# Two-layer adaptive-norm transformer: the three late norms applied by ScalarE, the second layer's norm batch by batch, its attention unrolled

## The chip, the cores and the metric

One NeuronCore of one Trainium2 chip runs the whole program. The metric is the device time of one execution in microseconds (us), as a median of several runs. TensorE's granted clock has two levels here, written as a share: 0.5 is 1.2 GHz, 1.0 is 2.4 GHz.

## The reference

Input `x` has 4 batches of 512 tokens of 128 features. Two layers follow each other; each modulates with six vectors `sa, ca, ga, sb, cb, gb` per batch, made from a conditioning row.

```
h = layernorm(x) * (1 + ca) + sa
x = x + ga * attention(h)
h = layernorm(x) * (1 + cb) + sb
x = x + gb * experts(h)
```

Layer 0 has softmax attention with relative positions (16 heads of 8) and 14 experts, of which each token takes the best one. Layer 1 has linear attention and 8 experts:

```
q = (elu(q) + 1 + 1e-4) / sqrt(8);  k = elu(k) + 1 + 1e-4
num = q . cumsum(k v);  den = q . cumsum(k) + 1e-4
y = layernorm((num / den) @ Wout.T + bout) * gamma + beta
```

`elu(t) + 1` is `max(t + 1, exp(min(t, 0)))`. So there are five layer norms; the program numbers them 0 to 4, and the change is about the last four.

## The kernel before, in words

Tokens lie 128 to a tile, 16 tiles, 4 to a batch. `x_tok` holds the residual stream with a token on each partition, `x_norm` is a buffer of the same size. Every engine has its own program, written in order by hand; semaphores join them. Names of tiles in the profile are those of the memory they lie in: `x_tok` and the features `feat` lie in `q`, the values `v_one`, the copy `v_cur` and the running `state` in `rel_v`, masked weights `a_m` in `ring`.

A norm goes so: VectorE (DVE) takes statistics of each tile (`stats_of`, L538), aggregates all 16 (`norm_stats`, L546), ScalarE (ACT) takes the root (`deviation`, L1020), DVE the reciprocal, and then DVE applies the norm to each tile.

- Norms 1 and 4 are those ahead of the experts (`modulate`, L769 and L773): DVE applies them together with the modulation by rows, two operations a tile, eight a batch. The results are stored to DRAM for the gathers, turned by TensorE (PE, `turn4`, L1193), copied by ACT to `h_all`, and used by PE for the router's logits (`route`, L1381), the next batch's turn before this batch's logits.
- Norm 2 stands between layer 0's experts and layer 1's attention. GpSimd (POOL) gathers the experts' results a tile at a time (L499); `combine(0)` on DVE gates and adds them and takes the statistics batch by batch. Only when the fourth batch is there does `norm(2)` aggregate all 16 tiles and apply the norm (L554). PE turns the batches, ACT scales them into `h_all` (L1029), PE makes the values (`values_of`, L1364), and waits for all four batches before the first; DVE adds the bias into `v_one` (L931).
- Layer 1's attention runs two batches at a time, in a hardware loop of two turns on each engine (`Fori`). A turn copies its half of the values to `v_cur`, clears `state`, makes four projections on PE (q and k of two batches, L1489), takes the minimum on DVE (L952), the exponential on ACT (L1158), then on DVE the maximum (L955) and the small constant (L958, L960). PE turns the two k features, and eight steps follow (L1483, L1504, L1513, L1519), whose last is closed by ACT's copy (L1167), a turn on PE and the division on DVE (`normalize`, L967 to L971). `nth` gives the semaphore count of a named step, plus the count of a whole turn times the loop's register.
- Norm 3 closes that attention: statistics, root, and 16 operations on DVE (L554); PE turns the batches, ACT scales them into the two halves of `yT` (L1180), PE turns them back (`back`) and DVE adds them to `x_tok` (`residual`, L753).

Of the kernel before, what the change touches and what calls it, by code (L numbers as in the profile page):

```python
# [34 lines left out]
P = 128  # L35
# [52 lines left out]
def slot_of(g):  # L88
# [6 lines left out]
PE1 = (QK + ["turn0", "turn1", "a0"]  # L95
       + [e for s in STEPS for e in [f"out{s}"] + ([f"sum{s}"] if s // 2 < CT - 1 else []) + ([f"a{s + 1}"] if s + 1 in STEPS else []) + [f"t{s}"]])
AT_STEPS = [[f"den{s}", f"rden{s}", f"at{s}"] for s in STEPS]
DVE1 = (["v", "zero"] + [f"min{w}" for w in QK] + [f"{e}{w}" for w in QK for e in ("max", "fin")]
        + [e for s in STEPS for e in [f"m{n}_{s}" for n in range(3)] + (AT_STEPS[s - 1] if s else [])
           + ([f"state{s}"] if s // 2 < CT - 1 else [])] + AT_STEPS[-1])  # L100
ACT1 = [f"exp{w}" for w in QK] + ["ktok0", "ktok1"] + [e for s in STEPS for e in (f"raw{s}", f"out{s}")]
POOL1 = ["q0", "q1"] + [e for s in STEPS for e in [f"m{s}"] + ([f"q{s + 2}"] if s + 2 in STEPS else [])]
# [9 lines left out]
def nth(steps, name, turn=0):  # L112

    return turn * len(steps) + steps.index(name) + 1
# [7 lines left out]
def adaln_kernel(nc: bass.Bass, t: dict, out: bass.AP):  # L122
    with ExitStack() as ctx:
# [80 lines left out]

        bqk1 = sb("bqk1", [P, 2])
        den = sb("den", [P, 2, H])
# [44 lines left out]
        v_cur = later[:, n_one:n_one + 2 * CT * H * VW].rearrange("p (u c h f) -> p u c h f", u=2, c=CT, f=VW)  # L251

        state = later[:, n_one + 2 * CT * H * VW:n_one + 2 * CT * H * VW + 2 * H * 32].rearrange("p (u h f) -> p u h f", u=2, f=32)
# [43 lines left out]
        ln_mv, ln_std, ln_norm, ln_turn, ln_h = sem("mean_var_ready"), sem("std_ready"), sem("norm_ready"), sem("norm_turned"), sem("h_ready")  # L297
        v_proj, v_done = sem("values_projected"), sem("values_ready")
# [41 lines left out]
        def lanes_of_prep(i):  # L340

            return 0 if i < HQ else 1 + (i - NPREP) // HQ

# [96 lines left out]
        def _(pool):  # L440
# [64 lines left out]
            with pool.Fori(0, B // 2) as k:  # L505
# [21 lines left out]
        def _(dve):  # L527
# [13 lines left out]
            def norm_stats(m, src, done=False):  # L541
# [6 lines left out]
                dve.wait_ge(ln_mv, m)  # L548

            def norm_apply(m, src):  # L550
                dve.wait_ge(ln_std, m)
                link(dve.reciprocal(rstd[:, :], std[:, :]))
                for c in range(NT):
                    ins = dve.tensor_scalar(x_norm[:, c, :], src[:, c, :], mean_var[:, c, 0:1], rstd[:, c:c + 1],  # L554
                                            ALU.subtract, ALU.mult)
                    if c % CT == CT - 1:
                        ins.then_inc(ln_norm, 1)
# [631 lines left out]
        def _(pe):  # L1189
# [277 lines left out]
            with pe.Fori(0, B // 2) as k:  # L1467
# [26 lines left out]
                for s in STEPS:  # L1494
# [26 lines left out]
                    if s + 1 in STEPS:  # L1521
                        weights(s + 1)
# [93 lines left out]
```

## Time and profile before

| what | value |
|---|---|
| median of three runs | 886.02 us (882.87 to 887.28) |
| the profiled execution | 886.8 us, of which the span is 885.0 us |
| mean granted TensorE clock | 0.907 |
| busy: PE, DVE, ACT, POOL | 714.8, 543.1, 401.2, 281.2 us |
| chain that ended last, by engine | PE 69%, DVE 14%, DMA 5%, POOL 5%, issue 4%, ACT 2% |

The span runs from the first to the last instruction; the rest of the execution's time lies around it. The first 510 us are layer 0's attention, in which PE is busy nearly throughout. Norm 1 and the router fill about 513 to 552, layer 0's experts 552 to 627 with the gathers at the end, norm 2 and the values 627 to 645, the two turns of layer 1's attention 645 to 739, norms 3 and 4 and the router 739 to 794, its experts the rest.

A line of the timeline gives the start, the time it took, engine, line, operation, tiles and count, and in brackets how long the engine had been idle and what it waited for. A chain line gives start, time and what ran. Times of both views are from the span's start.

### The profile page before, as it was taken

The numbers are of one execution on the slowest core, as the hardware profiler recorded it, in microseconds if no ns is written. First come the engines' busy times: TensorE is split into PE (matmuls) and PEld (weight loads), VectorE is DVE, ScalarE is ACT, GpSimd is POOL, SyncE is SP. The second block draws the span as 40 slices with busy tenths as digits, with TensorE's granted clock in tenths as the row PEclk, the third lists the DMA queues.
The fourth block names the chain that finished last, engine by engine and source line by source line (L and its number), as shares of the span: only waits on it lengthen the run. The fifth ranks groups of instructions, "written<-read, shape, count | busy, mean of one in ns | idle before, by whom it ended". The sixth has DMA issues, their size and how long they took to land.

```text
span 885.0 us, 22213 instructions
## 1 busy us (share of the span) xinstructions
PE 714.8 (81%) x8869; PEld 508.1 (57%) x8869; DVE 543.1 (61%) x1273; ACT 401.2 (45%) x951; POOL 281.2 (32%) x260
## 2 busy tenths in 40 slices
PE   4789999999999999999999852781379696517992
PEld 2356666666666666666666641661246365517992
DVE  5646666657666676666766587233566666762554
ACT  3736666656656555666566321341222322203441
POOL 0033333333333333333332000745225251005741
PEclk9989999999999999999999975896589899657996
DMA  8300003000030100303000220781000003108753
GB/s 317 99 7 2 1 3 97 11 18 1 3 96 2 26 2 3 97 2 91 2 3 2 89 104 5 192 140 48 16 1 2 0 0 120 48 14 269 239 156 107
DMA packets 35582, 53.94 MB, mean 61 GB/s; under 512 B 8304, under 2 KB 26736, under 8 KB 35104
## 3 DMA queue, kind: packets, MB, share of 16 engines
q1 hardware_dynamic: 27824, 43.99, 16.5%
q0 software_dynamic: 2912, 5.97, 3.3%
q10 hardware_dynamic: 4752, 2.64, 1.0%
q8 instruction: 69, 1.13, 0.5%
q14 instruction: 25, 0.20, 0.1%
HBM read 36.60 MB, written 7.60 MB: 50 GB/s over the span
## 4 chain that ended last, share of the span: by engine, by line
PE 69%; DVE 14%; DMA 5%; POOL 5%; issue 4%; ACT 2%; SPq 1%; DVEq 0%; ACTq 0%; POOLq 0%
PE banks L1193 16%; PE banks L1252 13%; PE banks L1259 7%; PE banks L1307 6%; PE banks L1288 6%; POOL rel_v L476 3%; PE banks L1414 3%; PE banks L1411 2%; PE banks L1424 2%; PE banks L1483 2%; PE banks L1513 2%; PE banks L1504 2%; PE banks L1226 2%; DMA rel_v<-tokens,tok_of 2%; POOL x_norm L499 2%
## 5 line engine op out<-in xcount | busy, mean ns | idle before, releaser
L656 DVE TENSOR_REDUCE neg_max<-banks 128x1 f32<-128x512 f32 x256 | 175.5, 686 | 151.8 <-PE banks L1259 151.5
L1060 ACT ACTIVATE probs<-banks,neg_max 128x512 f32<-128x512 f32 x256 | 176.1, 688 | 168.8 <-DVE neg_max L656 168.8
L454 POOL TENSOR_TENSOR qst<-q,cst_h 128x512 f16<-128x512 f16 x64 | 66.5, 1039 | 284.1 <-PE banks L1259 279.7
L1193 PE MATMUL banks<-cst,probs 128*128 128x128 f32 x1024 | 137.4, 273 | 6.2 <-DVE ring L651 3.3
L1252 PE MATMUL banks<-rel_k,q2st 128*128 128x512 f16 x512 | 133.6, 384 | 8.4 <-POOL q2st L458 8.4
L1193 PEld LDWEIGHTS banks<-cst,probs 128*128 128x128 f32 x1024 | 119.3, 141 | 36.0 <-issue 9.6
L458 POOL TENSOR_TENSOR q2st<-q,cst_h 128x512 f16<-128x512 f16 x64 | 87.8, 1372 | 18.8 <-DMA q<-q 18.8
L476 POOL DMA_INDIRECT rel_v<-tokens,tok_of x52 | 49.7, 956 | 136.5 <-DVE tok_of L857 62.4
L651 DVE COPY ring<-banks 128x512 f32<-128x512 f32 x128 | 87.1, 681 | 1.9 <-PE banks L1193 1.8
L1067 ACT COPY ring<-banks 128x512 f32<-128x512 f32 x128 | 74.2, 580 | 12.4 <-PE banks L1193 12.4
L1259 PE MATMUL banks<-k,qst 128*32 128x512 f16 x1024 | 78.8, 385 | 0.0
L1288 PE MATMUL banks<-ring,rel_v 128*16 128x128 f32 x2048 | 78.1, 273 | 0.3 <-DVE ring L651 0.3
L1252 PEld LDWEIGHTS banks<-rel_k,q2st 128*128 128x128 f16 x512 | 39.7, 98 | 66.8 <-issue 36.0
L1193 PE MATMUL banks<-cst,x_norm 128*128 128x128 f32 x96 | 23.6, 407 | 62.3 <-DVE x_norm L554 38.5
L1288 PEld LDWEIGHTS banks<-ring,rel_v 128*16 128x16 f32 x2048 | 54.4, 97 | 28.7 <-issue 0.9
L1307 PE MATMUL banks<-ring,v_all 128*32 128x128 f32 x2048 | 67.0, 273 | 0.0
L1307 PEld LDWEIGHTS banks<-ring,v_all 128*32 128x32 f32 x2048 | 56.7, 110 | 0.5 <-issue 0.3
L1193 PEld LDWEIGHTS banks<-cst,x_norm 128*128 128x128 f32 x96 | 17.0, 214 | 67.2 <-DVE x_norm L554 40.7
L1060 ACT ACTIVATION_READ_ACCUMULATOR probs<-banks,neg_max 128x1 f32 x256 | 49.6, 194 | 0.0
L1414 PE MATMUL banks<-k,ring 128*128 128x128 f32 x300 | 45.0, 287 | 0.5 <-DVE k L887 0.3
L893 DVE SCALAR_TENSOR_TENSOR q<-banks,ring,q 128x128 f32<-128x128 f32 x92 | 25.9, 345 | 31.6 <-ACT q L1117 31.6
L1117 ACT ACTIVATE q<-banks,ring 128x128 f32<-128x128 f32 x92 | 26.3, 368 | 34.0 <-PE banks L1414 34.0
(200 smaller groups left out, 982.2 us busy)
## 6 DMA issues: line engine op xcount, KB each, us to landing
ring<-in_experts_dram SPq DMA_DIRECT2D x23, 516.0 KB
q<-q SPq DMA_DIRECT2D x32, 256.0 KB
ring<-in_experts_dram SPq DMA_DIRECT2D x29, 129.0 KB
rel_v<-in_rel_v_dram SPq DMA_DIRECT2D x1, 3584.0 KB, 16.1
tokens<-x_norm SPq DMA_DIRECT2D x8, 256.0 KB, 2.3
rel_v<-in_w_dram SPq DMA_DIRECT2D x1, 2048.0 KB, 7.6
results_by_expert<-k ACTq DMA_DIRECT2D x29, 64.0 KB, 4.2
ring<-in_w_dram SPq DMA_DIRECT2D x1, 1792.0 KB, 6.8
```

Source lines behind the costliest of these rows:

```text
L458: pool.tensor_tensor(q2st[:, u], q2[:, lb % 2, :, :, lanes].rearrange("p h x l -> p x l h"), bc(m_query.unsqueeze(1).unsqueeze(3), shape), ...
L476: pool.indirect_dma_start(out=x_row[n][:, j, :], out_offset=None, in_=x_rows, in_offset=bass.IndirectOffsetOnAxis(ap=tok_of[:, j:j + 1], a ...
L651: dve.tensor_copy(p_t[:, slot_of(group_at(s)), :, b, :], W[2 + k % 2].rearrange("p (c m) -> p c m", c=CT)).then_inc(kept_dve, 1)
L656: dve.tensor_reduce(neg_max[:, n % 4:n % 4 + 1], scores_bank(n), AX.X, ALU.max, negate=True).then_inc(max_ready, 1)
L1060: act.activation(probs[:, n % 4, :], scores_bank(n), ACT.Exp, bias=neg_max[:, n % 4:n % 4 + 1], accum_out=row_sum[:, b, g:g + 1]).then_inc ...
L1067: act.copy(p_t[:, slot_of(group_at(s)), :, b, :], W[2 + k % 2].rearrange("p (c m) -> p c m", c=CT)).then_inc(kept_act, 1)
L1193: ins = pe.transpose(dst[:, P * c:P * c + P], src(c), ident[:, :])
L1252: pe.matmul(scores_bank(n), q2st[:, u, HQ * b:HQ * b + HQ].rearrange("p q l h -> p (q l h)"), rel_k[:, half, XW - L - QG * g:XW - QG * g], ...
L1259: ins = pe.matmul(scores_bank(n)[32 * q:32 * q + 32, :], qst[:, s % 2, HQ * b + q].rearrange("p l h -> p (l h)"), k4[:, b, q, :], start=Fa ...
L1288: ins = pe.matmul(W[7][32 * pair:32 * pair + 2 * DK, P * (g % UG):P * (g % UG) + P], rel_v[:, y:y + 2, :].rearrange("p y d -> p (y d)"), c ...
L1307: ins = pe.matmul(W[4][32 * q:32 * q + 32, P * b:P * b + P], v_all[:, CT * b + c, 32 * q:32 * q + 32], p_t[:, lo:lo + UG, c, b, 32 * q:32 ...
L1414: ins = pe.matmul(W[2 * (j % 2)][:, P * f:P * f + P], w1[:, u, P * f:P * f + P], xT[:, j % 2, :], start=True, stop=True)
```

## The change

Norms 1 to 4 are written as `rstd * x + shift`, with `shift = -mean * rstd` made by DVE (`norm_scales`), and applied by ACT as an Identity with scale and bias per partition (`normed`), one instruction a tile. For norms 1 and 4 DVE then does the modulation in two operations a batch, on 512 columns each, and ACT's order is two batches' norm, then the third batch's norm, the copy of the first turned batch, the fourth's norm, and the other copies. For norm 3 ACT applies all 16 tiles before it scales the first turned batch. Norm 2 goes batch by batch inside `combine`: aggregate, root, reciprocal, shift, `normed`, turn, modulation, values. DVE keeps the values of a batch behind the next batch's shift.

The loop over halves is written out in full. `v_cur` is gone. The features split the minimum and exponential otherwise: ACT takes `Relu(-t)` from PSUM and then `exp(-that)`, where DVE had taken `min(t, 0)`. The second half's projections and the clearing of its state are written ahead of the closing turn and division of the first half.

```diff
+            def norm_scales(m):
+                dve.wait_ge(ln_std, norm_turn(m))
                 link(dve.reciprocal(rstd[:, :], std[:, :]))
-                for c in range(NT):
-                    ins = dve.tensor_scalar(x_norm[:, c, :], src[:, c, :], mean_var[:, c, 0:1], rstd[:, c:c + 1],
-                                            ALU.subtract, ALU.mult)
...
+                dve.scalar_tensor_tensor(shift[:, :], mean_var[:, :, 0], -1.0, rstd[:, :], ALU.mult, ALU.mult).then_inc(sc_ready, 1)
...
                 norm_stats(m, x_tok, True)
...
+                norm_scales(m)
                 for c in range(B):
-                    for i in tiles:
-                        ins = dve.scalar_tensor_tensor(x_norm[:, i, :], x_tok[:, i, :], mean_var[:, i, 0:1], mod_row[:, n, c, 1, :],
-                                                       ALU.subtract, ALU.mult)
...
+                    xs = x_norm[:, CT * c:CT * c + CT, :]
+                    dve.wait_ge(sc_normed, B * n + c + 1)
+                    link(dve.tensor_tensor(xs, xs, bc(mod_row[:, n, c, 1, :].unsqueeze(1), [P, CT, D]), ALU.mult))
+                    dve.tensor_tensor(xs, xs, bc(mod_row[:, n, c, 0, :].unsqueeze(1), [P, CT, D]), ALU.add).then_inc(x_modded, 1)
...
+            def batch_norm(c):
+                four = slice(CT * c, CT * c + CT)
+                stats_of(x_tok, c)
...
+                for i in range(CT * c, CT * c + CT):
+                    ins = dve.bn_aggr(mean_var[:, i, :], stats[:, i, :])
+                ins.then_inc(b_mv, 1)
+                dve.wait_ge(b_std, c + 1)
+                link(dve.reciprocal(rstd[:, four], std[:, four]))
+                dve.scalar_tensor_tensor(shift[:, four], mean_var[:, four, 0], -1.0, rstd[:, four], ALU.mult, ALU.mult).then_inc(sc_ready, 1)
...
                     if n == 0:
                         dve.wait_ge(x_added, c + 1)
-                        stats_of(x_tok, c)
+                        batch_norm(c)
+                        if c:
+                            keep_values(c - 1)
...
+            def normed(src, c, signal):
+                for i in range(CT * c, CT * c + CT):
+                    ins = act.activation(x_norm[:, i, :], src[:, i, :], ACT.Identity, scale=rstd[:, i:i + 1], bias=shift[:, i:i + 1])
+                ins.then_inc(signal, 1)
...
-            with act.Fori(0, B // 2) as k:
+            for k in HALVES:
...
                 for i, w in enumerate(QK):
-                    act.wait_ge(v1, nth(DVE1, f"min{w}", k))
-                    done(act.activation(feat[:, i, :], feat[:, i, :], ACT.Exp))
+                    act.wait_ge(p1, nth(PE1, w, k))
+                    done(act.activation(feat[:, i, :], W[i], ACT.Relu, scale=-1.0, bias=bqk_less[:, i % 2:i % 2 + 1]))
+                    act.wait_ge(a1, nth(ACT1, f"below{w}", k))
+                    done(act.activation(feat[:, i, :], feat[:, i, :], ACT.Exp, scale=-1.0))
...
             deviation(3)
+            act.wait_ge(sc_ready, B + 2)
+            for c in range(B):
+                normed(x_norm, c, ln_norm)
...
                     if s + 1 in STEPS:
                         weights(s + 1)
+                    elif k + 1 in HALVES:
+                        projections(k + 1)
                     ac(f"out{s}")
                     turn4(out_t, lambda n: out_sb[:, u, P * n:P * n + P], p1)
```

**ACT between layer 0's experts and the features of layer 1, before** (`q` is the features, `banks` is PSUM):

```order
L1020 ACT_TABLE_LOAD
L1020 ACTIVATE std<-mean_var,cst 128x16 [waits mean_var_ready]
L1029 ACTIVATE h_all<-banks,modx 128x512 [waits norm_turned] x4
L1152 UNCONDITIONAL_BRANCH
L1152 ISA
L1158 ACT_TABLE_LOAD
L1158 ACTIVATE q<-q 128x512 [waits block1_dve]
```

The same place of the change, from its fourth batch on:

```order
L1193 ACTIVATE std<-mean_var,cst 128x4 [waits batch_mean_var_ready]
L1054 ACTIVATE x_norm<-q,shift,rstd 128x128 [waits norm_scales_ready]
L1054 ACTIVATE x_norm<-q,shift,rstd 128x128 x3
L1197 ACTIVATE h_all<-banks,modx 128x512 [waits norm_turned]
L1204 ACTIVATE q<-banks,bqk_less 128x512 [waits block1_pe]
L1206 ACT_TABLE_LOAD
L1206 ACTIVATE q<-q 128x512 [waits block1_act]
```

The root, the norm and the modulation of a batch now stand together, four times over, and the load of the exponential's table stands behind the first Relu, where it had stood ahead of the first wait of the features.

**PE where the first half of layer 1's attention ends, before** (the loop's end, after which the four L1489 of the next turn follow):

```order
L1513 MATMUL banks<-ring,rel_v 9x128 x3
L1472 REGISTER_ALU
L1193 MATMUL banks<-cst,q 128x128 [waits block1_act]
L1193 MATMUL banks<-cst,q 128x128 x3
L1469 REGISTER_ALU
L1467 REGISTER_ALU [waits block1_dve]
L1467 COMPARE_AND_BRANCH
```

The same place of the change:

```order
L1572 MATMUL banks<-ring,rel_v 9x128 x3
L1543 MATMUL banks<-h_all,wT 128x512 x4
L1249 MATMUL banks<-cst,q 128x128 [waits block1_act]
L1249 MATMUL banks<-cst,q 128x128 x3
L1249 MATMUL banks<-cst,q 128x128 [waits block1_dve]
```

The projections (L1543) moved ahead of the last step's turn, and the wait for DVE's division at the loop's end is gone.

**ACT at norm 3 in the change** (before, the row of L1054 was not there):

```order
L1049 ACTIVATE std<-mean_var,cst 128x16 [waits mean_var_ready]
L1054 ACTIVATE x_norm<-x_norm,shift,rstd 128x128 [waits norm_scales_ready]
L1054 ACTIVATE x_norm<-x_norm,shift,rstd 128x128 x15
L1231 ACTIVATE yT<-banks,modx 128x512 [waits norm_turned] x2
L1231 ACTIVATE yT<-banks,modx 128x512 [waits out_turned,norm_turned] x2
```

All 16 norms stand ahead of the first scaling of a turned batch.

## Rows read from the trace of the kernel before

**Rows 1.** Chain that ended last, norm 2 and first features: start, us, what.

```profile
622.71 1.42 POOL x_norm L499
624.43 2.51 DMA x_norm<-results_by_expert,pos
...
654.35 1.11 PE banks L1193 x4
```

**Rows 2.** Timeline, norm 2 to the first features: start, us, engine, line, what.

```profile
621.44 1.14 DVE L870 SCALAR_TENSOR_TENSOR x_norm<-x_norm,r_w,ring 128x128 f32<-128x128 f32 x4 [2.09 <-DMA x_norm<-results_by_expert,pos]
...
626.97 1.14 DVE L870 SCALAR_TENSOR_TENSOR x_norm<-x_norm,r_w,ring 128x128 f32<-128x128 f32 x4 [2.75 <-DMA x_norm<-results_by_expert,pos]
...
629.77 1.17 DVE L546 BATCH_NORM_AGGREGATE mean_var<-stats 128x2 f32<-128x6 f32 x16
...
631.68 4.19 DVE L554 TENSOR_SCALAR x_norm<-q,mean_var,rstd 128x128 f32<-128x128 f32 x16
...
637.87 1.28 ACT L1158 ACT_TABLE_LOAD   x1
...
637.90 5.96 PE L1364 MATMUL banks<-wT,h_all 128*128 128x128 f32 x32 [0.87 <-ACT h_all L1029]
...
645.04 3.69 PE L1489 MATMUL banks<-h_all,wT 128*128 x8 [1.18 <-DVE rel_v L931]
...
649.45 0.74 DVE L955 SCALAR_TENSOR_TENSOR q<-banks,bqk,q 128x512 f32<-128x512 f32 x1
```

**Rows 3.** Stretches: PE, PEld, DVE, ACT, POOL busy, granted clock, DMA share, GB/s.

```profile
640.00:642.00 2.00, 2.00 (x11) 2.00 (x11) 1.16 (x6) 0.00 (x0) 0.00 (x0) 0.50 0.00 0
642.00:644.00 2.00, 1.86 (x15) 1.67 (x14) 1.59 (x9) 0.00 (x0) 0.00 (x0) 0.91 0.00 0
```

**Rows 4.** Timeline, from the first to the second half of layer 1's attention.

```profile
687.85 1.22 PE L1513 MATMUL banks<-ring,rel_v 128*9 128x128 f32 x32
...
690.47 0.17 DVE L967 TENSOR_SCALAR den<-banks 128x16 f32<-128x16 f32 x1 [1.27 <-PE banks L1193]
...
691.09 0.29 DVE L971 TENSOR_TENSOR x_norm<-banks,rden 128x128 f32 x1 [0.15 <-DVE rden L969]
...
691.98 3.70 PE L1489 MATMUL banks<-h_all,wT 128*128 x8 [1.55 <-DVE x_norm L971]
...
701.28 1.11 PE L1193 MATMUL banks<-cst,q 128*128 128x128 f32 x4 [1.86 <-DVE q L960]
```

**Rows 5.** Timeline, norm 3 to the residual of layer 1.

```profile
749.68 4.19 DVE L554 TENSOR_SCALAR x_norm<-x_norm,mean_var,rstd 128x128 f32<-128x128 f32 x16
...
752.00 0.78 ACT L1180 ACTIVATE yT<-banks,modx 128x512 f32<-128x512 f32 x1 [2.71 <-PE banks L1193]
...
755.56 1.29 DVE L753 TENSOR_TENSOR q<-q,banks 128x512 f32<-128x512 f32 x2 [1.70 <-PE banks L1193]
```

**Rows 6.** Timeline, norm 1 and the modulation of layer 0.

```profile
520.52 1.14 DVE L769 SCALAR_TENSOR_TENSOR x_norm<-q,mean_var,ring 128x128 f32<-128x128 f32 x4
...
525.12 1.11 PE L1193 MATMUL banks<-cst,x_norm 128*128 128x128 f32 x4 [1.01 <-DVE x_norm L773]
...
530.04 1.09 PE L1193 MATMUL banks<-cst,x_norm 128*128 128x128 f32 x4
```

**Rows 7.** Groups by line and form: count, busy us, mean ns of one, idle before.

```profile
L1117 ACT ACTIVATE q<-banks,ring 128x128 f32<-128x128 f32 x92 | 26.3, 368 | 34.0 <-PE banks L1414 34.0
...
L1049 ACT ACTIVATE q<-banks,vec 128x512 f16<-128x512 f32 x16 | 11.0, 684 | 3.1 <-PE banks L1226 3.1
...
L1029 ACT ACTIVATE h_all<-banks,modx 128x512 f32<-128x512 f32 x8 | 6.1, 774 | 4.7 <-PE banks L1193 4.7
L1158 ACT ACTIVATE q<-q 128x512 f32<-128x512 f32 x8 | 5.0, 630 | 12.1 <-DVE q L952 12.0
```

**Rows 8.** Groups by line and form, DVE.

```profile
L875 DVE TENSOR_TENSOR q<-q,x_norm 128x512 f32<-128x512 f32 x8 | 5.6, 699 | 0.3
```

**Rows 9.** Timeline of ACT, the first expert tile of layer 1.

```profile
806.01 1.14 ACT L1117 ACTIVATE q<-banks,ring 128x128 f32<-128x128 f32 x4 [1.85 <-PE banks L1414]
```

More of the change, by code:

```diff
@@ L94, with in_turn, ahead @@
 STEPS = range(2 * CT)
[L95 to L102, printed above, removed]
+HALVES = range(B // 2)
+def in_turn(steps):
+    return [(k, e) for k in HALVES for e in steps(k)]
+def ahead(k, names):
+    return [(k + 1, e) for e in names] if k + 1 in HALVES else []
+PE1 = [(0, w) for w in QK]
+DVE1 = [(0, "zero")]
+for _k in HALVES:
+    PE1 += [(_k, e) for e in ("turn0", "turn1", "a0")]
+    DVE1 += [(_k, f"{e}{w}") for w in QK for e in ("max", "fin")]
+    for _s in STEPS:
+        PE1 += [(_k, f"out{_s}")] + ([(_k, f"sum{_s}")] if _s // 2 < CT - 1 else [])
+        PE1 += [(_k, f"a{_s + 1}")] if _s + 1 in STEPS else ahead(_k, QK)
+        PE1 += [(_k, f"t{_s}")]
+        DVE1 += [(_k, f"m{n}_{_s}") for n in range(3)] + ([(_k, f"{e}{_s - 1}") for e in ("den", "rden", "at")] if _s else [])
+        DVE1 += [(_k, f"state{_s}")] if _s // 2 < CT - 1 else []
+    DVE1 += ahead(_k, ["zero"]) + [(_k, f"{e}{STEPS[-1]}") for e in ("den", "rden", "at")]
+ACT1 = in_turn(lambda k: [f"{e}{w}" for w in QK for e in ("below", "exp")] + ["ktok0", "ktok1"] + [e for s in STEPS for e in (f"raw{s}", f"out{s}")])
+POOL1 = in_turn(lambda k: ["q0", "q1"] + [e for s in STEPS for e in [f"m{s}"] + ([f"q{s + 2}"] if s + 2 in STEPS else [])])
 CST = {}
@@ L112, in nth @@
 def nth(steps, name, turn=0):
-    return turn * len(steps) + steps.index(name) + 1
+    return steps.index((turn, name)) + 1
 def cut(i, n=1):
@@ L1143, in _ @@
             deviation(1)
+            act.wait_ge(sc_ready, 1)
+            for c in range(2):
+                normed(x_tok, c, sc_normed)
             turned(1, lambda c: h_all[:, c, :], None, None)
@@ L1147, in _ @@
             tile_steps(0)
-            deviation(2)
-            turned(2, lambda c: h_all[:, c, :], *modded(1, 1, 0))
-            with act.Fori(0, B // 2) as k:
+            for c in range(B):
+                four = slice(CT * c, CT * c + CT)
+                act.wait_ge(b_mv, c + 1)
+                act.activation(std[:, four], mean_var[:, four, 1], ACT.Sqrt, bias=eps).then_inc(b_std, 1)
+                act.wait_ge(sc_ready, c + 2)
+                normed(x_tok, c, ln_norm)
+                act.wait_ge(ln_turn, 2 * B + c + 1)
+                act.activation(h_all[:, c, :], W[c], ACT.Identity, scale=modx[:, 1, 1, c:c + 1], bias=modx[:, 1, 0, c:c + 1]).then_inc(ln_h, 1)
+            for k in HALVES:
                 def done(ins):
@@ L1181, in _ @@
             deviation(4)
+            act.wait_ge(sc_ready, B + 3)
+            for c in range(2):
+                normed(x_tok, c, sc_normed)
             for c in range(B):
+                if c + 2 < B:
+                    normed(x_tok, c + 2, sc_normed)
                 act.wait_ge(ln_turn, 4 * B + c + 1)
```

106 lines of the change are left out of this document (51 added, 55 removed).

## The prediction

> **What bounds the kernel now.** I read the chain of waits first, then the timeline of the places that the edits touch, then the granted clock there, and last the groups by form for prices. The first 510 us, layer 0's attention, are touched by no edit, so all of the change is decided in four short places. In the first, POOL's gathers and then one long single file hold the end: the last gather lands at 624.43 + 2.51 = 626.94 [rows 1], DVE gates, adds and takes statistics until 629.77, aggregates 16 tiles in 1.17, and begins to apply the norm at 631.68; once ACT's last batch is modulated, PE makes all values from 637.90 in 5.96 and begins the projections at 645.04 [rows 2]. One engine works at a time there, and PE waits for the fourth batch before it uses the first. PE's second turn of features starts at 654.35 [rows 1], 9.31 after the projections. The second place is the seam between the two halves: PE ends the last step at 687.85 + 1.22 = 689.07 but begins the next projections at 691.98, because a turn and a division (690.47 to 691.38) and the loop's return come first; the second turn follows at 701.28, again 9.3 later [rows 4]. The third is norm 3, where DVE applies the norm from 749.68 to 753.87, ACT scales the first turned batch at 752.00, while DVE is still at it, and the residual starts at 755.56 [rows 5]. The fourth is the pair of modulated norms, where DVE's eight operations of a batch take two groups of 1.14 [rows 6].
>
> **The price of a norm on ACT.** The trace before has no Identity from SBUF on 128 columns with both operands per partition. The nearest row is the Sigmoid of 128 columns with a bias operand: 0.368 for one [rows 7], four in 1.14 [rows 9], so each further one adds 0.257. The scale operand's price is the difference of two 512-column rows, 0.774 with scale and bias against 0.684 with bias alone, 0.09 [rows 7]. So 0.458 for the first and 0.347 for each further one: 1.50 a batch, 5.66 for 16. Ends: 0.257 if the second operand hides too, and 0.774, which four times the columns cost. I take 0.347, being nearest in form.
>
> By this, moving a plain multiply and add to ACT is no bargain by itself: DVE applies the norm to 16 tiles in 4.19 [rows 5], ACT in 5.66. The Trainium skill ("ScalarE: Activation LUTs", Rules for kernel authors) says the same against the change: multiply, add and relu belong on VectorE. The same page (What ACT_TABLE_LOAD costs) prices an ACTIVATE at 186 ns plus 0.833 ns a column plus some 93 ns for each per-partition operand, less 93 ns back to back, an estimate of 0.386 for each further one; the forecast would be about 1 us later by it.
>
> **The change part by part**, against the profiled execution (886.8).
>
> 1. Norm 1 with modulation. DVE loses 32 operations and gains one small one (the shift, about 0.2; between nothing and the 0.285 of a 128-column operation [rows 6]) and eight of 0.70 [rows 8]. First batch before: 520.52 + 2 x 1.14, turned from about 522.9. Now: shift to 520.7, ACT to 522.3, two operations to 523.8: a microsecond late. Later batches: ACT 1.5 and DVE 1.4 against DVE's 2.2, so the second turn comes at about 525.3 instead of 525.12, and from there PE is the bound as before, with a turn and logits in turn until the fourth batch's turn at 530.04 [rows 6]. That batch is ready at 520.8 + 16 x 0.347 + 0.6 (the copy between) + 1.4 = 528.4, 1.6 early. Behind ACT's third norm queues the first copy (0.6), which PE's logits need right behind the second turn: just met. **+0.2.** The stores to DRAM start a little later and end earlier, long before the gathers that need them. Nothing gained: the removed DVE time beyond the first batch lay beside PE.
>
> 2. Norm 2 by batches. Three batches are normed, turned and projected while later gathers run. For the fourth: DVE to 629.77 as before; four aggregates instead of 16, at 0.073 each plus a start, 0.35 instead of 1.17; root and reciprocal about 0.65 (0.74 before, from 630.94 to 631.68); shift 0.2 and a handover 0.06: 631.03. ACT 1.50 to 632.53, turn 1.11 [rows 1] to 633.7, modulation 0.77 [rows 7] to 634.5, values of one batch 5.96 / 4 = 1.49 to 636.05 [rows 2]. Projections at 636.1 instead of 645.04: **-8.95.** The copy `v_cur` and the loop's entry, which lay ahead of the features, go with it; clearing `state` is hidden by ACT's work. Behind DVE's added wait for a batch's values stands the next batch's gating; the values come some 9.1 after a batch has landed and the last two batches land 626.97 - 621.44 = 5.5 apart [rows 2], so the wait ends just as the next batch lands.
>
> 3. Features of the first half. PE has been idle for most of the gathers, so the clock will be at the low level when the projections start; before, it reached the high one only in the stretch from 642, with PE at work since 637.90 [rows 3]. The first projection then takes up to twice 3.69 / 4 = 0.92, say 1.8: 637.9. ACT: Relu 0.68 [rows 7], nearest the 512-column row with a bias; the table load 1.28 [rows 2], which had lain in ACT's idle time and now stands in line; exponential 0.63 [rows 7]: 640.6. Three further features on ACT at 0.68 + 0.63 and 0.15 of handover, 1.46 each: 645.0. DVE's pair for one feature is (654.35 - 649.45) / 4 = 1.22 [rows 1, 2], so the second turn comes at about 646.2, 10.1 behind the projections, where 9.3 were before: **+0.75.** ACT is now the bound here, and the four DVE minima that it replaces no longer count.
>
> 4. The seam. Projections at 689.07 instead of 691.98, behind them (3.70) the closing turn, at 692.8 instead of about 689.8 [rows 4]. ACT has the first exponential at about 691.4 without a table load, but DVE stands in its order at the division, which waits for that turn: 692.8 + 0.7 + 0.91 = 694.4. Then four pairs, 4.9: second turn at 699.4 instead of 701.28: **-1.9.** ACT's fourth exponential is ready by 696, in time.
>
> 5. Norm 3. ACT starts at about 749.94, behind the shift, and ends 16 tiles at 755.6, where DVE ended at 753.87. In ACT's order the first scaling stands behind all 16: 756.4 instead of 752.8. PE then turns the batch back (0.7 at the high clock, 1.1 at the low one): the residual starts between 757.1 and 758.1 instead of 755.56 [rows 5], and may be spread by the slower turns: +1.5 to +2.9, I take **+2.0.**
>
> 6. Norm 4 with modulation: as the first, **+0.2.**
>
> The steps of the attention themselves keep their work; their loop registers lie in idle time of the sequencers: nothing, bounded by -1 and +1. Sum: 0.2 - 8.95 + 0.75 - 1.9 + 2.0 + 0.2 = -7.7, so 879.1 for a run like the profiled one, which lay 0.8 above the median; against the median, 886.02 - 7.7 = **878.3**.
>
> **The rivals.**
>
> A. ACT's norms are cheaper than assumed (0.257 each): parts 1 and 6 gain 0.3 each instead of losing 0.2, part 2 0.4, part 5 1.4 more: 875.5. For it: four Sigmoids show that much overlap. Against it: the operand's 0.09 shows in the rows.
>
> B. The gathers are stretched. POOL's 622.71 gather took 1.42 where the others take 0.94 [rows 1], with a DVE addition of 512 columns beside it. DVE now does more in that time. Three more such gathers are +1.4, a longer stay at the low clock in part 3 up to +1.5: 881.2.
>
> C. The batches do not overlap as written: if a batch's way from landing to values takes longer than I add up, DVE's wait for values holds the next batch's gating, a microsecond for each microsecond, and at worst part 2 gives little: 881 to 887.
>
> D. Slower: ACT becomes the bound. One mechanism, the Identity's price a. From 0.347 to about 0.45 the sum worsens by 20 a (16 tiles in norm 3, four in the last batch of norm 2); above it the slack of 1.6 in parts 1 and 6 is gone and 52 instructions lie on the path. At a = 0.45 the change still gives -5.6; -5.6 + 52 x (a - 0.45) is zero at a = 0.56; at the upper end of 0.774 it would be 886.02 + 11.2 = 897. For it: ACT waits behind its own queue at each of these places, and no row shows the form. Against it: the 512-column row is four times as long as the work. The rule of the Trainium skill named above ("ScalarE: Activation LUTs") points this way.
>
> **How the numbers follow.** Forecast 0.58, with its own range of 876 to 880.9; A 0.12, B 0.14, C 0.10, D 0.06. About 0.5% of the time, 4.4 us, is what a measurement of this kernel tells from no change; so faster means below 881.6. That holds for the forecast, A, most of B and little of C: 0.82. Same: 0.12. Slower: 0.06. The range reaches from A's lower end, 874.5, to 884 within C; D and the rest of C are left out above, a little below.
>
> **What would show it.** Right: the projections start some 9 us earlier, relative to the last gather; the exponential's table load lies between the first Relu and the first exponential; the seam's four projections follow the last step without a gap; the residual of layer 1 starts later behind norm 3, and ACT's four norms of a batch take about 1.5. Wrong: gathers above 0.94 in greater number, a first turn in norm 1 more than 1.5 late, ACT's norms above 0.45 apart, or steps of the attention of another length than before.

## The result, and the profile after

The changed kernel takes 878.65 us (median of 15 runs, 875.5 to 881.74) where the kernel before takes 884.57 in the same sessions (15 runs, 882.17 to 888.66): 5.9 less, a ratio of 0.9933, with an interval of 0.9917 to 0.9948. The forecast was 878.3. The profiled execution took 880.74, its span is 878.9, where the span before was 885.0: 6.1 less.

The timeline of the changed kernel at norm 1, from the last gather of norm 2 to the second turn of features, at the seam, and at norm 3 (start, us, engine, line, what):

```profile
520.43 4.73 ACT L1054 ACTIVATE x_norm<-q,shift,rstd 128x128 f32<-128x128 f32 x12 [0.60 <-DVE shift L580]
...
525.12 1.12 PE L1249 MATMUL banks<-cst,x_norm 128*128 128x128 f32 x4 [0.32 <-DVE x_norm L788]
...
530.05 1.09 PE L1249 MATMUL banks<-cst,x_norm 128*128 128x128 f32 x4
...
625.59 0.94 POOL L525 DMA_INDIRECT x_norm<-results_by_expert,pos  x1 [0.31 <-issue]
...
627.96 0.88 DVE L892 TENSOR_TENSOR rel_v<-banks,brow 128x128 f32<-128x128 f32 x4 [0.84 <-PE banks L1518]
628.76 1.13 DVE L904 SCALAR_TENSOR_TENSOR x_norm<-x_norm,r_w,ring 128x128 f32<-128x128 f32 x4
...
631.55 0.38 DVE L882 BATCH_NORM_AGGREGATE mean_var<-stats 128x2 f32<-128x6 f32 x4
...
632.71 1.65 ACT L1054 ACTIVATE x_norm<-q,shift,rstd 128x128 f32<-128x128 f32 x4 [0.44 <-DVE shift L886]
...
634.41 1.12 PE L1249 MATMUL banks<-cst,x_norm 128*128 128x128 f32 x4 [1.50 <-ACT x_norm L1054]
...
636.39 2.07 PE L1518 MATMUL banks<-wT,h_all 128*128 128x128 f32 x8 [0.87 <-ACT h_all L1197]
638.26 4.73 PE L1543 MATMUL banks<-h_all,wT 128*128 128x512 f32 x8
...
640.91 1.28 ACT L1206 ACT_TABLE_LOAD   x1
642.21 0.63 ACT L1206 ACTIVATE q<-q 128x512 f32<-128x512 f32 x1
...
645.38 0.66 PE L1249 MATMUL banks<-cst,q 128*128 128x128 f32 x4 [2.39 <-DVE q L986]
...
647.90 1.12 PE L1249 MATMUL banks<-cst,q 128*128 128x128 f32 x4 [1.87 <-DVE q L986]
...
681.96 1.23 PE L1572 MATMUL banks<-ring,rel_v 128*9 128x128 f32 x32
...
683.11 3.70 PE L1543 MATMUL banks<-h_all,wT 128*128 128x512 f32 x8
...
685.00 0.63 ACT L1206 ACTIVATE q<-q 128x512 f32<-128x512 f32 x1
...
686.65 0.60 PE L1249 MATMUL banks<-cst,q 128*128 128x128 f32 x4
...
687.79 0.29 DVE L997 TENSOR_TENSOR x_norm<-banks,rden 128x128 f32<-128x128 f32 x1
687.99 0.74 DVE L981 SCALAR_TENSOR_TENSOR q<-banks,bqk,q 128x512 f32<-128x512 f32 x1
...
692.89 1.11 PE L1249 MATMUL banks<-cst,q 128*128 128x128 f32 x4 [1.86 <-DVE q L986]
...
741.03 6.26 ACT L1054 ACTIVATE x_norm<-x_norm,shift,rstd 128x128 f32<-128x128 f32 x16 [0.60 <-DVE shift L580]
...
747.20 1.43 ACT L1231 ACTIVATE yT<-banks,modx 128x512 f32<-128x512 f32 x2
...
749.36 1.40 DVE L772 TENSOR_TENSOR q<-q,banks 128x512 f32<-128x512 f32 x2 [8.36 <-PE banks L1249]
```

The reader should see four things. From the last gather's issue to the projections it is 638.26 - 625.59 = 12.67, where it was 645.04 - 624.43 = 20.61 [rows 1, 2]. The table load stands between the first Relu and the first exponential. In the seam PE begins the projections where the last step ends, but the closing turn comes only at 686.65 and DVE's first maximum at 687.99, 2.4 behind the first exponential's end (685.63). In norm 3 ACT needs 6.26 for 16 tiles, and the residual starts 8.3 behind the norm's first operation, where it was 5.9 [rows 5].

The granted clock of the changed kernel around both places (stretch; PE, PEld, DVE, ACT, POOL busy; granted clock):

```profile
636.00:638.00 2.00, 1.61 (x7) 1.61 (x8) 0.00 (x0) 0.34 (x1) 0.00 (x0) 0.50 0.00 0
...
642.00:644.00 2.00, 0.99 (x3) 0.16 (x1) 1.09 (x2) 1.96 (x5) 0.00 (x0) 1.00 0.00 0
...
646.00:648.00 2.00, 0.13 (x2) 0.10 (x2) 1.78 (x4) 1.02 (x2) 0.52 (x2) 0.84 0.00 0
648.00:650.00 2.00, 2.00 (x12) 1.13 (x12) 0.00 (x0) 0.59 (x1) 0.96 (x1) 0.50 0.00 0
```

0.50 is 1.2 GHz, 1.00 is 2.4 GHz. PE makes the fourth batch's values at the low level, and falls back to it after it has waited 2.39 and 1.87 for features.

Single executions spread by 3 us either way, so each edit is judged by the stage in which it lies. The table gives, from the timelines of all profiled runs, the time from the start of one operation to the start of the other (us): **L0**, layer 0's residual to its logits; **Ex**, layer 0's first token gather to the first gather of results; **Ga**, that to the last gather; **N2**, last gather to projections; **F1**, projections to second turn of features, first half; **S1**, that turn to the first step's matmuls with the values, first half, so the step's scores; **Seam**, the last step's end to the second turn of the second half; **S2**, as S1, second half; **N3**, norm 3's reciprocal to the residual; **L1**, norm 4's reciprocal to layer 1's logits.

| run | L0 | Ex | Ga | N2 | F1 | S1 | Seam | S2 | N3 | L1 | span |
|---|---|---|---|---|---|---|---|---|---|---|---|
| before | 21.38 | 51.96 | 19.69 | 20.61 | 9.31 | 5.07 | 12.21 | 5.07 | 6.17 | 14.15 | 885.0 |
| after | 21.70 | 53.58 | 19.21 | 12.67 | 9.64 | 5.08 | 9.70 | 5.07 | 8.82 | 14.47 | 878.9 |
| e1 | 21.70 | 52.66 | 19.22 | 12.11 | 9.65 | 4.32 | 9.71 | 4.72 | 5.89 | 14.56 | 872.8 |
| e2 | 21.68 | 51.63 | 18.72 | 12.69 | 9.30 | 5.07 | 9.81 | 2.75 | 8.82 | 14.46 | 874.7 |
| e3 | 21.70 | 54.11 | 20.18 | 17.14 | 8.75 | 4.46 | 9.71 | 4.62 | 8.82 | 14.46 | 882.9 |
| e4 | 21.69 | 53.78 | 19.21 | 12.68 | 10.24 | 4.97 | 12.35 | 5.06 | 8.82 | 14.46 | 881.1 |
| e5 | 21.39 | 52.88 | 19.22 | 12.08 | 9.64 | 4.21 | 9.72 | 5.07 | 8.82 | 14.15 | 875.4 |
| e6 | 21.70 | 53.47 | 18.71 | 12.68 | 9.64 | 2.75 | 9.72 | 2.74 | 8.83 | 14.47 | 872.2 |
| e7 | 21.70 | 51.94 | 19.71 | 12.09 | 8.59 | 4.03 | 9.71 | 5.07 | 8.81 | 14.47 | 872.6 |
| e9 | 21.69 | 51.63 | 18.72 | 12.67 | 9.65 | 4.32 | 7.71 | 5.07 | 8.82 | 14.47 | 873.3 |
| e10 | 21.39 | 53.07 | 18.73 | 12.68 | 8.37 | 4.34 | 7.71 | 4.23 | 6.54 | 14.15 | 871.0 |
| e11 | 21.39 | 53.94 | 19.22 | 12.68 | 8.37 | 2.75 | 7.71 | 2.74 | 6.53 | 14.15 | 866.8 |
| e12 | 21.69 | 51.70 | 19.19 | 12.11 | 9.64 | 3.94 | 9.71 | 5.08 | 8.83 | 14.46 | 873.7 |

### The profile page after: what moved, and what is told of

It is laid out like the page before. It is cut to its first block, busy times and chain, and to the rows that moved or that the text cites. A ratio compares the mean times of both kernels' runs of the same rounds, so it can differ in the third digit from the quotient of the medians.

```text
span 878.9 us, 21884 instructions
## 1 busy us (share of the span) xinstructions
PE 722.1 (82%) x8869; PEld 513.6 (58%) x8869; DVE 523.5 (60%) x1194; ACT 429.7 (49%) x1025; POOL 280.7 (32%) x260
## 3 DMA queue, kind: packets, MB, share of 16 engines
q8 instruction: 72, 1.18, 0.6%
## 4 chain that ended last, share of the span: by engine, by line
PE 69%; DVE 13%; DMA 5%; POOL 4%; ACT 4%; issue 3%; SPq 1%; DVEq 0%; ACTq 0%; POOLq 0%
PE banks L1249 15%; PE banks L1308 13%; PE banks L1315 8%; PE banks L1363 6%; PE banks L1344 6%; POOL rel_v L502 3%; PE banks L1463 3%; PE banks L1460 3%; PE banks L1473 2%; PE banks L1536 2%; PE banks L1572 2%; PE banks L1282 2%; PE banks L1561 2%; ACT x_norm L1054 2%; DMA rel_v<-tokens,tok_of 2%
```

## The experiments

Each starts from the changed kernel and undoes or adds one thing (e10 and e11 several); ratios are against the kernel before, measured on the same chip. A measured 0.9933 is thus the changed kernel itself. In the diffs, a minus is a line of the changed kernel.

**e1, norm 3 on DVE again.**

```diff
-            norm_scales(3)
+            dve.wait_ge(ln_std, norm_turn(3))
+            link(dve.reciprocal(rstd[:, :], std[:, :]))
+            for i in range(NT):
+                ins = dve.tensor_scalar(x_norm[:, i, :], x_norm[:, i, :], mean_var[:, i, 0:1], rstd[:, i:i + 1],
+                                        ALU.subtract, ALU.mult)
...
-            for c in range(B):
-                normed(x_norm, c, ln_norm)
```

> The change with norm 3 applied by DVE again, 16 operations, the rest as changed. Theory (ACT's queue: its 16 norms stand ahead of the first scaling): from norm 3's reciprocal to the residual 6.2 us as before the change instead of 8.8, and the whole about 2.6 us faster than the change, a ratio to the kernel before of about 0.990 where the change has 0.993. Rival (something behind norm 3 sets the end, such as the turns back at the low clock): the residual starts little earlier, ratio as the change.

875.13 us, ratio 0.9894 (0.9871 to 0.9917). Its timeline:

```profile
737.75 4.19 DVE L1028 TENSOR_SCALAR x_norm<-x_norm,mean_var,rstd 128x128 f32<-128x128 f32 x16
...
740.07 0.78 ACT L1234 ACTIVATE yT<-banks,modx 128x512 f32<-128x512 f32 x1 [2.71 <-PE banks L1252]
...
743.35 1.28 DVE L772 TENSOR_TENSOR q<-q,banks 128x512 f32<-128x512 f32 x2 [1.41 <-PE banks L1252]
```

ACT scales the first turned batch while DVE still applies the norm, and N3 is 5.89 instead of 8.82: 2.9 of the stage come back. Some 0.6 of that goes with PE's clock in the turns back, which was 1.00 here (742.7 to 743.4) and 0.50 in the changed kernel (748.26 to 749.36); in e10 and e11 below, with the same edit and a clock of 0.50 and 0.53 there, N3 is 6.54 and 6.53, so 2.3 come back. Norm 3 on ACT costs time; the change would be better without it.

**e2, the seam in the old order** (closing turn and division first, then the projections; minima still on ACT, loop still written out).

```diff
-        PE1 += [(_k, f"a{_s + 1}")] if _s + 1 in STEPS else ahead(_k, QK)
+        PE1 += [(_k, f"a{_s + 1}")] if _s + 1 in STEPS else []
...
-                    elif k + 1 in HALVES:
-                        projections(k + 1)
...
+                if k + 1 in HALVES:
+                    dv(f"at{STEPS[-1]}")
+                    projections(k + 1)
```

> The change with the second half's projections and the clearing of its state behind the closing turn and division again, the loop still written out. Theory (projections under the closing turn are the gain): from the last step's end to the second turn of features 11.6 to 12.2 us instead of 9.7, the whole about 2.0 us slower than the change. Rival (the hardware loop's return and registers were the cost): at most 0.5 us slower.

877.07 us, 0.9918 (0.9892 to 0.9944), and the seam takes 9.81 instead of 9.70. The theory fell. Its timeline:

```profile
678.51 1.22 PE L1573 MATMUL banks<-ring,rel_v 128*9 128x128 f32 x32
...
680.44 0.66 PE L1250 MATMUL banks<-cst,q 128*128 128x128 f32 x4 [0.71 <-ACT q L1216]
...
681.98 3.70 PE L1544 MATMUL banks<-h_all,wT 128*128 128x512 f32 x8 [0.88 <-DVE x_norm L998]
...
684.52 0.75 DVE L982 SCALAR_TENSOR_TENSOR q<-banks,bqk,q 128x512 f32<-128x512 f32 x1 [0.22 <-ACT q L1207]
...
689.54 0.66 PE L1250 MATMUL banks<-cst,q 128*128 128x128 f32 x4 [1.86 <-DVE q L987]
```

The last step ended at 679.73 (678.51 + 1.22). The projections start 2.25 behind that, the first maximum 4.79. In the changed kernel the projections start at the last step's end, 683.19, and the first maximum at 687.99, 4.80 behind it. What the early projections gain, the late closing turn takes back, on DVE's queue.

The rival's number came: the seam is 0.1 longer. Of the 2.40 by which it lies below the kernel before (12.21), 0.66 lies ahead of the projections (2.25, where it was 2.91 [rows 4]), and most of that between the division's end and the projections, where the loop's return was: 0.60 before, 0.06 here. The other 1.74 lies behind the projections, where DVE had the copy `v_cur`, the clearing and the four minima in line; no run takes these apart in the old order. The whole is 1.6 below the changed kernel, not above it; in this trace S2 is 2.75, as the clock stayed at 1.00 (690 to 692).

**e4, the minima on DVE again** (four operations more on DVE, four fewer on ACT, in each half).

```diff
+                for i, w in enumerate(QK):
+                    pe(w)
+                    j = R_BQKV + i % 2
+                    done(dve.tensor_scalar(feat[:, i, :], W[i], vec[:, j:j + 1], 0.0, ALU.add, ALU.min))
...
-                    done(act.activation(feat[:, i, :], W[i], ACT.Relu, scale=-1.0, bias=bqk_less[:, i % 2:i % 2 + 1]))
-                    act.wait_ge(a1, nth(ACT1, f"below{w}", k))
-                    done(act.activation(feat[:, i, :], feat[:, i, :], ACT.Exp, scale=-1.0))
+                    act.wait_ge(v1, nth(DVE1, f"min{w}", k))
+                    done(act.activation(feat[:, i, :], feat[:, i, :], ACT.Exp))
```

> The change with the features split as before it: DVE takes the four minima, ACT the exponential. Theory (in the first half ACT paces the features with the table load in its line, in the second DVE does, behind the closing division): first half 9.3 us from projections to second turn instead of 9.6, second half 2.7 us longer by the four minima; the whole about 2.4 us slower than the change. Rival (the split costs as much by the table load as it gives): no difference.

883.94 us, 0.9989 (0.997 to 1.0007). PE at the seam:

```profile
681.13 1.22 PE L1575 MATMUL banks<-ring,rel_v 128*9 128x128 f32 x32
682.28 3.70 PE L1546 MATMUL banks<-h_all,wT 128*128 128x512 f32 x8
...
694.70 1.11 PE L1252 MATMUL banks<-cst,q 128*128 128x128 f32 x4 [1.41 <-DVE q L991]
```

The seam is 12.35, 2.65 above the changed kernel and level with before (12.21); F1 is 10.24, 0.6 above it, where a little less than the changed kernel was expected. So the seam's gain hangs on the moved minima: with them on DVE, the new order is worth nothing. By the medians the whole is 5.3 above the changed kernel, where these two stages give 3.25; the intervals allow either.

**e9, the closing turn behind the first projection.**

```diff
-        PE1 += [(_k, f"a{_s + 1}")] if _s + 1 in STEPS else ahead(_k, QK)
+        PE1 += [(_k, f"a{_s + 1}")] if _s + 1 in STEPS else ahead(_k, QK[:1])
+    PE1 += ahead(_k, QK[1:])
...
-                        projections(k + 1)
+                        projections(k + 1, (0,))
...
+                if k + 1 in HALVES:
+                    projections(k + 1, (1, 2, 3))
```

> At the seam the closing turn of the first half stands behind the first of the four projections instead of behind all four; the rest as in the changed kernel. Theory (in the changed kernel the turn waits for four projections, DVE's division for the turn and all of DVE's maxima for the division, which gives back what the early projections gain): the turn starts 0.9 behind the projections' start instead of 3.5, the division ends before 686.5 on the changed trace's scale instead of 688.08, and the second turn comes 8.2 to 8.4 behind the last step's end instead of 9.70, so some 1.4 less. Rival (ACT's features or DVE's pairs are the bound anyway): it stays above 9.3.

875.82 us, 0.9915 (0.9885 to 0.9945); the seam takes 7.71, 2.0 less, more than the 1.4 expected. Its timeline:

```profile
678.73 1.12 PE L1544 MATMUL banks<-h_all,wT 128*128 128x512 f32 x2
679.70 0.60 PE L1250 MATMUL banks<-cst,q 128*128 128x128 f32 x4
680.13 2.74 PE L1544 MATMUL banks<-h_all,wT 128*128 128x512 f32 x6
...
681.61 0.74 DVE L982 SCALAR_TENSOR_TENSOR q<-banks,bqk,q 128x512 f32<-128x512 f32 x1
...
686.51 1.11 PE L1250 MATMUL banks<-cst,q 128*128 128x128 f32 x4 [1.86 <-DVE q L987]
```

The projections start at the last step's end and the maxima 2.81 behind it (678.80), where the changed kernel had 4.80. PE does the closing turn while ACT makes the first feature. This shows the queue behind the division to be the cause that e2 suggested.

**e3, norm 2 in one piece again** (DVE, as before; loop written out, minima on ACT).

```diff
-                        batch_norm(c)
-                        if c:
-                            keep_values(c - 1)
+                        stats_of(x_tok, c)
...
-            keep_values(B - 1)
+            norm_whole(2, x_tok)
+            for c in range(B):
+                keep_values(c)
```

> The change with norm 2 as before it: aggregated and applied for all 16 tiles by DVE behind the fourth batch, all values behind that. Theory (overlap of three batches with the gathers is the main gain): from the last gather's issue to the projections 20.6 us instead of 12.7, the features and first steps slightly shorter since PE's clock is high again by then (about -1), the whole about 7 us slower than the change. Rival (the added work beside the gathers stretches them): 5 us slower at most, with fewer gathers above 0.94 than the change has.

883.47 us, 0.9989 (0.9971 to 1.0008): 4.8 above the changed kernel by the medians. N2 is 17.14 against 12.67, but 20.6 was expected. Its timeline:

```profile
634.76 4.19 DVE L893 TENSOR_SCALAR x_norm<-q,mean_var,rstd 128x128 f32<-128x128 f32 x16
...
640.98 3.84 PE L1521 MATMUL banks<-wT,h_all 128*128 128x128 f32 x32 [0.87 <-ACT h_all L1076]
...
644.66 3.60 PE L1546 MATMUL banks<-h_all,wT 128*128 128x512 f32 x8
```

From the start of the values to the projections it is 3.68, where it was 7.14 before [rows 2]: the wait of 1.18 for DVE's last addition of the bias (L931) and the loop's entry is gone, and the values ran in 3.84 instead of 5.96. All of the 3.5 by which this run beats the kernel before in N2 lies there. The whole came out as the rival had it (5 at most), but not by its cause: this trace has three gathers above 1.2, the changed kernel's has one. The run puts back two things at once, the single piece and DVE as the engine that applies the norm; batches normed by DVE were not tried.

**e5, the two modulated norms on DVE again** (the eight operations a batch of before, for norms 1 and 4).

```diff
-                norm_scales(m)
+                dve.wait_ge(ln_std, norm_turn(m))
+                link(dve.reciprocal(rstd[:, :], std[:, :]))
...
-                    dve.wait_ge(sc_normed, B * n + c + 1)
-                    link(dve.tensor_tensor(xs, xs, bc(mod_row[:, n, c, 1, :].unsqueeze(1), [P, CT, D]), ALU.mult))
-                    dve.tensor_tensor(xs, xs, bc(mod_row[:, n, c, 0, :].unsqueeze(1), [P, CT, D]), ALU.add).then_inc(x_modded, 1)
```

> The two modulated norms go back to DVE's eight operations a batch; all else as in the changed kernel. In the changed trace the way from layer 0's residual to its logits took 21.70 us against 21.38 before, and layer 1's 14.47 against 14.15. Theory (ACT's shares of these two norms cost 0.3 each, PE being the bound behind the first batch): both stages go back to 21.4 and 14.15, some 0.6 less in all, too little for the times to show. Rival (ACT's share costs nothing, the 0.3 is chance): both stages stay at 21.7 and 14.5. A second rival: DVE's removed time was worth something, and the stages become longer than 21.7 and 14.5.

877.12 us, 0.9919 (0.9892 to 0.9945): by the times nothing can be told, by the stages both norms go back exactly, to 21.39 and 14.15. Each had cost 0.3.

**e7, one exponential of one column ahead of the features.**

```diff
+            act.activation(warm_out[:, :], eps, ACT.Exp)
             for k in HALVES:
```

> One exponential of one column stands ahead of ACT's first feature, so that the load of the exponential's table falls into the time in which ACT waits for PE's values. Theory (ACT is the bound of the first half's features and the load of 1.28 stands in line): the way from the projections to the second turn goes from 9.64 to about 8.4, 1.2 less. Rival (DVE's pairs, 1.2 a feature, or PE's first projection at the low clock are the bound): it stays above 9.2.

875.71 us, 0.9906 (0.988 to 0.9933); F1 is 8.59, 1.05 less. Its timeline:

```profile
632.47 1.28 ACT L1199 ACT_TABLE_LOAD   x1
633.76 0.20 ACT L1199 ACTIVATE warm_out<-cst 128x1 f32<-128x1 f32 x1
636.32 0.69 ACT L1206 ACTIVATE q<-banks,bqk_less 128x512 f32<-128x512 f32 x1 [2.36 <-PE banks L1545]
637.04 0.63 ACT L1208 ACTIVATE q<-q 128x512 f32<-128x512 f32 x1
```

The load now lies in ACT's idle time, and the first exponential follows its Relu at once. The Trainium skill ("ScalarE: Activation LUTs", What ACT_TABLE_LOAD costs) puts the load at some 1.283 us and a drain at some 1.38, 2.66 for every switch of tables. The load agrees; the drain does not show here, where in the changed kernel the load starts 0.01 behind the Relu's end and the exponential, at 642.21, 0.02 behind the load's, and taking the load out of the line gave back 1.05. The measurement decides: 1.28 was at stake, not 2.66.

**e6, PE kept busy** between the projections and the second turn, with matmuls whose result is not used (8 and 6 in the first half, 11 and 6 in the second; in the first half PE waits for DVE's last values ahead of them).

```diff
+                def busy(n):
+
+                    for _ in range(n):
+                        pe.matmul(W[5][:, 0:P], ident, causal, start=True, stop=True)
...
+                busy((8, 11)[k])
                 for u in range(2):
                     dv(f"fink{u}")
                     turn4(W[4 + 2 * u], lambda c: feat[:, 2 * u + 1, P * c:P * c + P], p1)
+                    if u == 0:
+                        busy((6, 6)[k])
```

> Matmuls without use (128 columns, into a free bank) stand between PE's last projection and the second turn of features, in both halves. In the changed trace PE idles there, the granted clock falls from 1.00 to 0.50 (646 to 654 and 690 to 699), and the way from the second turn to the end of the first step's scores is 5.08 in both halves; in the run with the old seam, where the clock stayed at 1.00, it was 2.75. Theory (the clock falls because PE waits): it stays at 1.00, both stages become about 2.8, the way from projections to second turn stays at 9.6 to 9.9, in all some 4 to 5 us less than the changed kernel, 872 to 874. Rival (the clock falls whatever PE does, or the matmuls delay the turns by as much as they give): the stages stay near 5, or the turns come later, and the time is that of the changed kernel or above it.

876.87 us (874.0 to 878.71), 0.9923 (0.9895 to 0.9951). The stretch that answers to 648 to 650 of the changed kernel, by the same columns:

```profile
646.00:648.00 2.00, 2.00 (x16) 1.07 (x16) 0.38 (x1) 0.97 (x2) 0.89 (x1) 1.00 0.00 0
```

S1 and S2 are 2.75 and 2.74 instead of 5.08 and 5.07, F1 and the seam as in the changed kernel: with PE kept busy, the clock does not fall, as the theory had it. The 4.6 so gained are measured in the profiled execution, the fastest of six at 874.0, but the median is only 1.8 below the changed kernel's; with these intervals the size of the gain in time stays open by this run alone.

**e10, four parts together** (the edits of e1, e5, e7 and e9), **and e11, the same with matmuls as in e6** (3 and 6 in each half).

> Four edits together on the changed kernel: norm 3 on DVE again, the two modulated norms on DVE again, one exponential ahead of the features, the closing turn behind the first projection of the seam. Theory (they lie in different places and add up): the stages of their single runs, -2.9 (norm 3), -0.6 (modulated norms), -1.05 (first half's second turn) and -2.0 (seam), -6.5 in all, so about 872 where the changed kernel's median is 878.65. Rival (what one gives the next takes back, by the clock falling earlier or longer, as the single runs' times, each some 1 to 3 below the changed kernel's, would allow): stages as expected but later steps longer, and a time of 875 or above.

> As the four edits together, with matmuls without use between PE's projections and the turns of features in both halves (3 and 6 in each). Theory (the clock falls where PE waits, and the matmuls hold it): each half's way from the second turn to the end of the first step's scores is 2.75 instead of 4 to 5.07, 3.5 to 4.6 less in all than the four edits alone: 868 to 869. Rival (in most executions the clock falls in other places too, as the single run with such matmuls, 4.6 less by stages but only 1.8 less by its median, would have it): no more than 2 below the four edits alone, 870 or above.

e10: 874.44 us, 0.9893 (0.9864 to 0.9923). e11: 870.18 us (868.04 to 874.95), 0.9856 (0.9827 to 0.9884), the fastest of this study. e10's stages are what the single runs gave (F1 8.37, seam 7.71, L0 and L1 21.39 and 14.15), but N3 is 6.54 where e1 had 5.89 (the turns back at the low clock, as said there), and the median lies between theory and rival. e11 stands 4.3 below e10 by the medians and 3.1 by S1 and S2 (1.59 and 1.49); its rival's bound was 2. Its 870.18 is 1.2 above what theory gave, as e10's median is 2.4 above its own.

**e12, the changed kernel once more.**

> The changed kernel itself once more, for the spread between executions and for a second trace. Theory (the way of layer 0's experts, 53.58 in its first trace against 51.96 before, is chance, as the runs so far show 51.6 to 54.1 there): it differs by 1 or more from the first trace, while the way from last gather to projections (12.67) and the seam (9.70) stay within 0.6. Rival (the change itself makes that way longer): it stays at 53.0 to 54.1. Median 877 to 880.

877.9 us, 0.9941 (0.9917 to 0.9964). Ex is 51.70 this time, 1.9 less than in the first trace of the same kernel, so the 1.62 by which that trace lay above the kernel before can be chance, as the theory had it. N2 is 12.11, 0.56 less.

## Why the prediction held, and where its steps missed

The forecast time was right to 0.35 us, and that is in part luck: 878.3 starts from 886.02, the median of three runs, and over fifteen runs the kernel before came out at 884.57. The measured gain is 5.9, 4.6 to 7.3 by the interval, and 1.8 less than the 7.7 that was forecast. Trace against trace, the stages in which the edits lie give -7.94 (N2) + 0.33 (F1) - 2.51 (seam) + 2.65 (N3) + 0.32 + 0.32 (L0, L1) = -6.8, and Ga, with one long gather fewer, -0.48: -7.3 in all. The span fell by 6.1, because other stages came out longer in this trace, Ex by 1.62 above all, which by e12 can be chance. The single terms:

1. **Norms 1 and 4**, +0.2 forecast, +0.32 measured each, and e5 gives both back. PE is the bound behind the first batch, as read: the second turn starts at 525.12 and the fourth at 530.05, where it was 530.04 [rows 6]. The layer's residual came 0.31 earlier in this execution, so equal times are 0.3 of loss.
2. **Norm 2 by batches**, -8.95 forecast, -7.94 from the last gather on. Of the missing 1.0, 0.6 is rival C in small: DVE adds the bias to the second batch's values first (627.96, 9.8 behind that batch's gating at 618.13, where 9.1 was reckoned), so the fourth batch is gated 3.17 behind its gather's issue and not 2.54. In e12, whose one long gather (615.52) lay in the third batch, those values were there in time: the gap was 2.60 and N2 0.56 less. 0.2 is the norm's price and 0.3 the values' at the low clock (1.87, not 1.55), and 0.1 came back elsewhere. And e3 shows that the term was not all the batches': they gave 4.5 to 4.8, the rest was the wait for DVE's last values and the loop's entry (1.2) and 2.1 of the values' clock. Behind the same 16 turns in 4.19, that clock stood at 0.50 before (638 to 642) and at 0.98 and 1.00 in e3 (640 to 644). Why is open; if it is chance, up to 2.1 of the 7.94 belongs to that one trace.
3. **Features of the first half**, +0.75 forecast, +0.33 measured. The load stood in line as said: e7 takes it out and gets 1.05. ACT was the bound, as each of DVE's four maxima starts within 0.1 of an exponential's end. The term was too large because ACT's features came 1.24 apart (exponentials at 642.21, 643.45, 644.68, 645.92) and not 1.46, 0.7 less over three. e4 shows that minima on DVE would be worse.
4. **The seam**, -1.9 forecast, -2.51 measured. The chain is the one worked out (projections, closing turn, division, four pairs), only shorter: the turn came 3.46 behind the last step's end, not 3.7, and the first maximum 1.34 behind the turn, not 1.6. But the working starts the gain at the early projections, and that step was wrong, as was e2's theory, which built on it. The queue behind the division, which the working named, takes all that they give: e2, without early projections, gains as much (2.40). The gain is lost when the minima go back to DVE (e4), and the working had credited neither the minima nor the loop's return (0.66 in e2) with anything here.
5. **Norm 3**, +2.0 forecast, +2.65 measured, inside the stated ends. The mechanism is shown by e1. The size was off by the norm's price: 16 tiles in 6.26 and not 5.66, 0.385 apart, not 0.347. The clock adds to it: the turns back ran at 0.50, where before they ran mostly at the high level (0.87 from 754.8 to 755.6). The Trainium skill's figures ("ScalarE: Activation LUTs", What ACT_TABLE_LOAD costs) had given an estimate of 0.386, and the trace agrees. The rule of the Trainium skill that multiplies and adds belong on VectorE ("ScalarE: Activation LUTs", Rules for kernel authors) spoke against this part of the change, and the runs agree: 2.9 of the stage in e1, 2.3 in e10. The same rule names relu and min, and there this case went the other way: with the minima back on VectorE (e4) the seam took 2.65 longer.

Of the rivals, A (cheaper norms) and D (ACT the bound, from 0.56) are excluded by 0.385. B did not happen: one gather of 16 took over 1.2, where before two did, and the number went from none to three over all runs (the last section shows with what it goes). C happened to the extent of 0.6.

What the prediction left out is the clock behind the features. It fell there in both halves of the two traces, before and after alike, and cost 2.3 a half against e6 (S1, S2).

## What to carry to other kernels

Before moving an operation earlier, look for what stands in order behind it on the engine that will use its result: here the early projections gave nothing until the one turn that DVE's queue hung on had come in front of three of them. Norming batch by batch paid where the batches arrive apart (norm 2, by 4.5 to 4.8; ScalarE applied it there, and whether VectorE would have done as well was not tried). Moving a norm to ScalarE cost time where VectorE was already streaming ahead of its readers (norm 3). And a short wait of PE can be paid twice, by the wait and by the work at the low clock behind it.

## What the runs showed that I had not expected

- PE's waits of 2.39 and 1.87 in the first half, with one turn of 0.66 between them, were followed by a granted clock of 0.50, and the first step's scores took 5.08; with PE kept busy it stayed at 1.00 and they took 2.75. In e2, waits of 1.35 and 1.86 in the second half left it at 1.00, and the scores took 2.75 too; in e9, waits of 1.12 and 1.86 there were followed by 0.50, and they took 5.07. In the first half of e7 and e9 the stage took 4.03 and 4.32. So a wait of this length does not always bring the clock down, and the fall comes at a different point in different executions.
- A gather of results on POOL takes 0.94, or 1.41 to 1.46. Before and after, a long one had DVE's addition of 512 columns beside it (613.79 of DVE, 613.85 of POOL in the changed kernel), but another such addition, at 624.34, stood beside a gather of 0.94. What goes with it is the order: over all thirteen traces, the 13 long gathers are those that started 0.05 to 0.10 behind the start of such an addition; those that started ahead of it, up to 0.05 behind it, or 0.62 and more behind it took 0.94 or 0.95. So small shifts decide how many there are. In the runs above, Ga is 18.7 with none, 19.2 with one, 19.7 with two and 20.2 with three: 0.5 each.
- Layer 0's expert stage (Ex) took between 51.63 and 54.11. In the changed kernel's first trace PE had waited 1.28 for a gather there and worked at a clock of 0.72 from 596 to 602, where it was 1.00 before. Whether the change shifts the mean of that stage is open: there is one trace of the kernel before.
